# Moving the selector and value copies, splitting one context load and reordering the routing of a fused expert and attention kernel

### What does this kernel compute?

```python
x = x + _L0_xattn_ref(_layernorm(x, axis=-1), ctx_2048)      # blockwise fp8 product with the context
x = x + _L0_ffn_ref(_layernorm(x, axis=-1), gate, gate_up, down)   # 64 experts, top 4 of a softmax router
x = x + _L1_xattn_ref(_layernorm(x, axis=-1), ctx_2048, ctx_2048)  # causal attention, keys = values = context
x = x + _L1_ffn_ref(_layernorm(x, axis=-1), w1, b1, ln_g, ln_b, w2, b2)   # ternary weights, int8 activations
```

### Which lines change?

It has five parts. In the routing stage, VectorE normalises batch 0 and takes its block scales between the steps that make the context's scales, and the context's steps for batches 1 and 2 are done in the first turn. The third of four table steps (`tabulate(2)`) gets its one-hot places from VectorE instead of GpSimd, and ScalarE spreads its tokens a turn earlier. The second load of the context becomes four loads between the stores of expert results. The selector and the values are written by ScalarE, one piece after each of eight experts (52 to 59), and the fills around them (`shift_b` and the ones beside the values) by GpSimd between the fetches for experts 58 to 62. `make_values` between `gather(0)` and `gather(1)` is gone.

```diff
-            sp.dma_start(ctx_c.rearrange("p (t d) -> p t d", t=TILES), ...).then_inc(sem("ctx_again"), 16)
-            with sp.Fori(CTX_TURN, KEY_TURN) as turn:
-                for u in range(UNROLL):
-                    store_rows(turn * UNROLL + u - LEAD, u + LEAD)
+            for s in range(CTX_TURN * UNROLL + LEAD, KEY_TURN * UNROLL + LEAD):
+                if s % 2 == 0 and (s - LEAD) // 2 - UNROLL < BATCH:
+                    b = (s - LEAD) // 2 - UNROLL
+                    if b == 0:
+                        sp.wait_ge(sem("y_done"), CTX_FREE)
+                    sp.dma_start(ctx_c[:, b * TPB * D:(b + 1) * TPB * D].rearrange("p (t d) -> p t d", t=TPB),
+                                 ctx_in[b].rearrange("(j p) d -> p j d", p=P)).then_inc(sem("ctx_again"), 16)
+                store_rows(s - 2 * LEAD, s)
...
+                if e == EXPERTS - 6:
+                    pool.wait_ge(sem("y_done"), VALUE_FREE)
+                    pool.memset(shift_b, 0.0).then_inc(made, 1)
+                if e > EXPERTS - 6 and e < EXPERTS - 1:
+                    vb = VA[e - EXPERTS + 5].rearrange("p (r c) -> p r c", c=VCOLS)
+                    pool.memset(vb[:, :, HD:VCOLS], 1.0).then_inc(made, 1)
...
             gather(0)
-            make_values()
             gather(1)
...
+                if i == 0:
+                    scale_ctx(1)
+                    scale_ctx(2)
...
+                if i == BATCH - 1:
+                    spread_tokens(BATCH - 2)
...
-            with act.Fori(SUM_TURN + 1, EXPERTS // UNROLL) as turn:
-                for u in range(UNROLL):
-                    for lag, step in enumerate(STEPS):
-                        step(turn * UNROLL + (u - lag), (u - lag) % UNROLL, True)
+            def value_part(n):
+                if n == 0:
+                    act.wait_ge(sem("y_done"), VALUE_FREE)
+                    act.wait_ge(sem("values_made"), HEADS_MADE)
+                if n < 4:
+                    act.copy(SEL.rearrange("p (h q) -> p h q", h=HEADS)[:, 4 * n:4 * n + 4, :],
+                             head_of[:, 4 * n:4 * n + 4].unsqueeze(2).to_broadcast([P, 4, P]))
+                else:
+                    b = n - 4
+                    act.copy(VA[b].rearrange("p (r c) -> p r c", c=VCOLS)[:, :, 0:HD],
+                             ctx_c[:, b * TPB * D:(b + 1) * TPB * D].rearrange("p (r d) -> p r d", d=HD))
+            for s in range(KEYS_LATE, EXPERTS):
+                for lag, step in enumerate(STEPS):
+                    step(s - lag, s - lag, True)
+                if s in range(KEYS_LATE + 4, KEYS_LATE + 12):
+                    value_part(s - KEYS_LATE - 4)
...
+            def locate(b, j):
+                dve.tensor_tensor(places[b % 2][:, j], iota_s[:].unsqueeze(1).to_broadcast([P, TOPK, SLOTS]),
+                                  rank[:, b * TPB + j, :].unsqueeze(2).to_broadcast([P, TOPK, SLOTS]), ALU.is_equal) \
+                    .then_inc(sem("last_places"), 1)
...
+                if b == BATCH - 2:
+                    dve.wait_ge(sem("table_step"), b - 1)
+                    for j in range(TPB):
+                        locate(b, j)
...
+            normalize(0)
+            dve.wait_ge(sem("cmax_turned"), 1)
...
+            block_scales()
+            dve.wait_ge(sem("cmax_spread"), 1)
```

More of the change, by code:

```diff
@@ L52 @@
 VCOLS = 32
-SELECTED = 1 + P // HEADS + 2
+HEADS_MADE = 1 + P // HEADS
 LATE = (48, 57, 64)
@@ L488, in _ @@
                     store_rows(s - 2 * LEAD, s)
-            sp.wait_ge(sem("y_done"), CTX_FREE)
-            sp.dma_start(ctx_c.rearrange("p (t d) -> p t d", t=TILES),
-                         ctx_in.rearrange("b (j p) d -> p (b j) d", p=P)).then_inc(sem("ctx_again"), 16)
-            with sp.Fori(CTX_TURN, KEY_TURN) as turn:
-                for u in range(UNROLL):
-                    store_rows(turn * UNROLL + u - LEAD, u + LEAD)
+            for s in range(CTX_TURN * UNROLL + LEAD, KEY_TURN * UNROLL + LEAD):
[6 more added lines that the diff above has]
+                store_rows(s - 2 * LEAD, s)
             for s in range(KEY_TURN * UNROLL, EXPERTS + LEAD):
@@ L590, in _ @@
                 b = i - 2
-                if b >= 2:
-                    pool.wait_ge(sem("table_step"), b - 1)
-                if b < BATCH - 1:
+                if b < BATCH - 2:
                     pool.wait_ge(sem("ranks_summed"), b + 1)
@@ L619, in late_keys @@
                 if n == 0:
-                    pool.wait_ge(sem("ctx_again"), 16)
+                    pool.wait_ge(sem("ctx_again"), 16 * BATCH)
                     pool.wait_ge(sem("kT_copied"), UNROLL * (b - 1))
@@ L655, in _ @@
                                        pattern=[[-1, HEADS]], channel_multiplier=1).then_inc(made, 1)
+                if e == EXPERTS - 6:
[4 more added lines that the diff above has]
+                    pool.memset(vb[:, :, HD:VCOLS], 1.0).then_inc(made, 1)
                 if e >= KEYS_LATE and e % 2 == 1:
                     late_keys(2, (e - KEYS_LATE) // 2)
-            pool.wait_ge(sem("y_done"), VALUE_FREE)
             for n in range(8):
                 late_keys(3, n)
[L662 to L672, removed]
             pool.wait_ge(sem("flag_ready"), 1)
@@ L871, in tabulate @@
                     pe.wait_ge(sem("tokens_spread"), (1 + TPB) * (b + 1) if not last(b) else (1 + TPB) * b + 2 * (j + 1))
-                    if b < BATCH - 1:
+                    if b < BATCH - 2:
                         pe.wait_ge(sem("places_made"), TPB * b + j + 1)
                     else:
-                        pe.wait_ge(sem("last_places"), j + 1)
+                        pe.wait_ge(sem("last_places"), TPB * (b - BATCH + 2) + j + 1)
                     for k in range(TOPK):
@@ L1072, in turned_scores @@
                 qt, heads = UNITS[u]
-                if b == 0 and u == 0:
-                    pe.wait_ge(sem("values_made"), SELECTED)
                 if u in (0, 4):
@@ L1094, in weigh_values @@
                 if u == 0:
-                    pe.wait_ge(sem("values_made"), SELECTED + 2 * (b + 1))
+                    pe.wait_ge(sem("values_made"), HEADS_MADE + 2 + b)
                 if u in (0, 4) and b * TPB + qt >= 1:
@@ L1254, in _ @@
                     act.copy(wqT, bf(bank[1][:, 0:256])).then_inc(sem("wqT_copied"), 1)
-                if i + 1 < BATCH:
-                    scale_ctx(i + 1)
+                if i == 1:
+                    scale_ctx(3)
                 if 1 <= i < BATCH:
@@ L1281, in _ @@
                     .then_inc(sem("logits_copied"), 1)
-            spread_tokens(BATCH - 2)
             act.wait_ge(sem("table_step"), BATCH - 2)
@@ L1330, in key_parts @@
                 if n == 0:
-                    act.wait_ge(sem("ctx_again"), 16)
+                    act.wait_ge(sem("ctx_again"), 16 * BATCH)
                     ins = act.copy(Kv[:, :, 0, :], k4)
@@ L1409, in copy_shift @@
                 if b == 0:
-                    act.wait_ge(sem("values_made"), SELECTED)
+                    act.wait_ge(sem("values_made"), HEADS_MADE + 1)
                 if b >= 1:
@@ L1556, in _ @@
             then(dve.reciprocal(rstd[:], rstd[:]))
[L1557 to L1564, removed]
             def steps(v, m):
@@ L1584, in normalize, with block_scales @@
                 later(ins)
-            def block_scales(b):
+            def block_scales():
                 dve.wait_ge(sem("dve_chain"), seq[0])
@@ L1591, in block_scales, with block_products @@
                 dve.reciprocal(xrec[:], xsafe[:]).then_inc(sem("xrec_ready"), 1)
+            def block_products(b):
                 for j in range(TPB):
@@ L1684, in place_last @@
                     dve.wait_ge(sem("table_step"), b - 1)
-                dve.tensor_tensor(places[b % 2][:, j], iota_s[:].unsqueeze(1).to_broadcast([P, TOPK, SLOTS]),
-                                  rank[:, t, :].unsqueeze(2).to_broadcast([P, TOPK, SLOTS]), ALU.is_equal) \
-                    .then_inc(sem("last_places"), 1)
+                locate(b, j)
             def weigh_choices():
@@ L1693, in weigh_choices @@
                 dve.tensor_scalar(nmax[:], top8[:, :, 0], -1.0, None, ALU.mult).then_inc(sem("nmax_ready"), 1)
+            normalize(0)
+            dve.wait_ge(sem("cmax_turned"), 1)
+            then(dve.tensor_reduce(cmax1[:], bank[0][0:TILES * KB, 0:P], AX.X, ALU.max))
+            dve.tensor_copy(cmaxb[:], cmax1[:].to_broadcast([TILES * KB, P])).then_inc(sem("cmaxb_ready"), 1)
+            block_scales()
+            dve.wait_ge(sem("cmax_spread"), 1)
+            then(dve.tensor_scalar(wsafe[:], bank[0][:, P:P + TILES * KB], 1e-6, None, ALU.max))
+            then(dve.reciprocal(wrec[:], wsafe[:]))
+            dve.tensor_scalar(wrec[:], wrec[:], FP8_MAX, None, ALU.mult).then_inc(sem("wrec_ready"), 1)
+            then(dve.tensor_scalar(wsafe[:], wsafe[:], 1.0 / FP8_MAX, None, ALU.mult))
+            block_products(0)
             ctx_steps(0)
@@ L1698, in _ @@
                     add_products(i - 1)
```

(16 more changed lines are left out.)

### What does the profiler show before the change?

The page is one execution under the profiler, slowest core; times in us unless marked ns, Lnnn a source line. Parts: engine busy times, 40 slices in busy tenths (PEclk is TensorE's granted clock), DMA queues, the critical chain, the costliest instruction groups (busy, mean ns, idle before and its releaser), DMA issues. The chain is left out here.

```text
span 392.4 us, 7852 instructions
## 1 busy us (share of the span) xinstructions
PE 255.8 (65%) x2655; PEld 208.1 (53%) x2655; DVE 276.1 (70%) x762; ACT 209.8 (53%) x454; POOL 186.0 (47%) x203
## 2 busy tenths in 40 slices
PE   0024467759979999996033598868888787571613
PEld 0013456658868999875033386636666564450302
DVE  3768998523435575984775847789897888859773
ACT  1135443844436666445030556369859965958562
POOL 2222265468877778896883797910401131051000
PEclk9999999999999999999556589968999999885556
DMA  7999999714585694442235202100000000000000
GB/s 259 310 306 284 281 319 293 205 49 118 149 244 153 195 299 130 115 118 79 81 76 205 84 26 82 29 1 3 2 2 27 2 2 30 2 0 0 27 1 28
DMA packets 33064, 45.28 MB, mean 115 GB/s; under 512 B 3200, under 2 KB 29056, under 8 KB 33024
## 3 DMA queue, kind: packets, MB, share of 16 engines
q1 hardware_dynamic: 28416, 34.28, 30.3%
q0 software_dynamic: 4608, 10.49, 9.5%
HBM read 36.37 MB, written 8.39 MB: 114 GB/s over the span
## 5 line engine op out<-in xcount | busy, mean ns | idle before, releaser
L607 POOL DMA_INDIRECT xe<-token_rows,ids x64 | 65.2, 1019 | 25.4 <-issue 21.3
L918 PE MATMUL bank<-xeT,arena 128*96 128x96 f32 x512 | 55.9, 254 | 0.0
L918 PEld LDWEIGHTS bank<-xeT,arena 128*96 128x96 f32 x512 | 50.7, 170 | 0.1
L1744 DVE TENSOR_TENSOR hTe<-sg,bank 96x96 f32<-96x96 f32 x64 | 15.9, 249 | 40.4 <-PE bank L928 34.6
L1083 PE MATMUL bank<-arena 96*128 96x128 bf16 x192 | 34.4, 233 | 11.6 <-ACT arena L1405 11.1
L699 POOL DMA_INDIRECT arena<-expert_rows,slot x32 | 32.9, 1029 | 17.8 <-issue 11.3
L928 PE MATMUL bank<-arena,hTe 96*96 96x256 f32 x128 | 39.1, 388 | 1.1 <-DVE ye L1753 1.1
L1943 DVE TENSOR_REDUCE snm<-bank 128x2 f32<-128x512 f32 (+1 forms) x48 | 31.9, 688 | 10.9 <-PE bank L1058 10.2
L1057 PE MATMUL bank<-arena 96*128 96x128 bf16 (+1 forms) x128 | 26.7, 281 | 15.3 <-DVE snm L1943 8.0
L1085 PE MATMUL bank<-arena 128*128 128x128 bf16 x192 | 34.3, 232 | 0.0
L1405 ACT ACTIVATE arena<-bank 128x512 f32<-128x512 f32 x48 | 27.6, 595 | 11.9 <-PE bank L1087 10.3
(11 more groups left out here) (260 smaller groups left out, 706.4 us busy)
## 6 DMA issues: line engine op xcount, KB each, us to landing
arena<-in_L_ffn_gate_up_proj SPq DMA_DIRECT2D x6, 1536.0 KB, 17.2
expert_rows<-ye SPq DMA_DIRECT2D x64, 96.0 KB
arena<-in_L_ffn_down_proj SPq DMA_DIRECT2D x6, 768.0 KB, 16.9
arena<-in_ctx SPq DMA_DIRECT2D x2, 1024.0 KB, 7.9
arena<-in_L_ffn_w SPq DMA_DIRECT2D x4, 512.0 KB, 6.6
arena<-in_L_ffn_gate_up_proj SPq DMA_DIRECT2D x1, 1728.0 KB, 10.0
arena<-in_L_ffn_gate_up_proj SPq DMA_DIRECT2D x1, 1344.0 KB, 10.7
x<-in_x SPq DMA_DIRECT2D x1, 1024.0 KB, 5.8
```

The costliest lines, as they stand in the source:

```text
L607: pool.indirect_dma_start(out=xe[0:SLOTS, e % XBUF, :], out_offset=None, in_=xn_rows, in_offset=bass.IndirectOffsetOnAxis(ap=ids[:, e:e + ...
L918: ins = pe.matmul(bank[2 + u % 2][0:INTER, half * SLOTS:(half + 1) * SLOTS], arena[:, bass.ds(e * EW + (2 * k + half) * INTER, INTER)], xe ...
```

### How fast was the old version?

| what | value |
|---|---|
| time, median of 3 runs | 394.58 us (394.39 to 396.13) |
| profiled execution's own time | 394.31 us |
| its span | 392.4 us |
| busy share: PE, DVE, ACT, POOL | 65%, 70%, 53%, 47% |
| granted TensorE clock, 90 to 170 us | 1.00 |
| granted TensorE clock, 180 to 212 us | 0.63 |
| PE busy, 90 to 170 us | 76.9 of 80 us |
| DVE busy, 30 to 66 us | 32.9 of 36 us |

### Did it help?

The edit saved 1.0% of the run time.

The changed kernel takes 391.67 us (median of 20 runs, 389.45 to 399.63); the kernel before, timed beside it, takes 395.08 us (median of 20 runs, 393.9 to 398.12). The ratio is 0.9898, with a 95% interval from 0.9872 to 0.9923: about 4 us faster. The ratio leaves disturbed runs out on both sides, so it is not quite the quotient of the medians. The profiled execution took 389.78 us with a span of 388.0 us, against 394.31 us and 392.4 us.

What follows compares the result with a forecast made beforehand. Three stages were taken to bound the kernel in turn: routing, experts and gathers. Gains of 1.0 + 2.0 - 2.2 + 6.9 = 7.7 us from 394.6 gave 386.9 us, 8 times in 10 between 383.0 and 390.5.

Steps and rivals of the forecast that it cites:

- I count all 6.9 us: Gathers: with GpSimd's selector and values block gone between the gathers, VectorE's earlier work moves up too, gaining 6.9 us.
- Routing, 1.0 us forecast: Routing: ids come sooner, but the first fetch also needs the fourth row store, so only about 1.0 us counts.
- Context in four loads, 2.0 us forecast: Experts: four loads between the stores give back most of TensorE's 2.44 us stand for a fetch, 2 us gained.
- The five fills among the last fetches, 2.2 us forecast: Experts: GpSimd's five fills take 2.4 us before the already late last fetch, with nothing hiding them, adding 2.2 us.
- the forecast's two terms there: Experts: 2.0 us gained by four context loads, against 2.2 us added by GpSimd's five fills.
- The shift should reach the end: Behind the gathers: order is fixed and every batch hangs on batch 1's addition, so its 6.9 us gain carries through.

### Why was the prediction wrong?

The forecast was 386.9 us, 7.7 us faster, in a range from 383.0 to 390.5 us; the kernel takes 391.67 us against 395.08 us, ratio 0.9898 (0.9872 to 0.9923), about 4 us faster. The direction was right, the size was not. The main cause of the gain is the one that was named: GpSimd no longer makes the selector and the values between the two gathers. With that part alone undone, and routing and context loads left as changed, the kernel takes 395.46 us, a ratio of 1.0018 (0.9980 to 1.0056) to the kernel before; and the stretch from the first gather to VectorE's addition of batch 1 takes 29.1 us with the block and 24.9 us without it.

In the two profiles the end moved up by 4.4 us: 1.9 us at the first fetch, minus 0.8 us in the stage of the experts, 4.1 us in the gathers, and minus 0.8 us behind them. The forecast's terms for the same stretches were 1.0, minus 0.2, 6.9 and 0 us, so the gathers hold 2.8 of the 3.3 us that are missing.

- **The step that failed: "I count all 6.9 us" of the block**, on the ground that VectorE's earlier work moves up with it. The stretch became shorter by 4.1 us, not by 6.9. The second gather did follow the first, and started 6.7 us sooner after it. The larger part of the rest, 1.9 us, was lost between the second gather's last row and the addition, to a collision. The addition of batch 0 releases four loads of the feed-forward's parameters. In the kernel before they were issued at 202 us. They ran beside the second gather there too, with a DMA share of 1.02 from 206 to 208 us, but its last row was issued only at 209.46 us, when they were nearly through (0.56 from 210 to 212 us), and landed in 2.8 us. In the changed kernel they are issued at 197.7 us, the second half of the gather is issued from 198.4 to 202.3 us into DMA engines that are busy for 0.81 to 1.02 of the time, and its last row takes 4.4 us to land. With these loads moved behind batch 1 it lands in 2.8 us again and the stretch takes 23.0 us. The Trainium skill's page "Trainium Kernel Development and Optimization", section "Key Constraints", says that transfers issued from the SP, ACT and POOL queues run on the same 16 DMA engines and interleave. This trace agrees: loads from SyncE's queue delayed rows that GpSimd asked for, by 1.6 us.
- **Most of the other 0.9 us of the block** went into an order that the forecast had not followed: the second gather's second half may start only when VectorE has added the second half of batch 0. That addition moved up by only 3.6 us, counted from the first gather. Formerly GpSimd came to its second half 3.3 us after the addition's end; now GpSimd stands there, 0.95 us in the changed kernel and 1.47 us in the kernels with the loads moved, and the eight rows of the second gather are issued over 10.2 us instead of 9.5 us.
- **Routing, 1.0 us forecast: not contradicted, not clear of noise.** The ids came 5.8 us sooner, and the first fetch only 1.9 us in the profile, because it waited for the fourth row store, which landed at 78.0 us instead of 78.6 us behind the expert weights. Over six kernels with the new order it came 0.9 us sooner than over two with the old one, but the six spread over 2.1 us. With the old order alone put back the kernel takes 392.58 us, 0.9 us more, and the intervals of the ratios overlap.
- **Context in four loads, 2.0 us forecast: borne out by one comparison, not by the others.** With one load again and all else as changed the kernel takes 394.34 us, 2.7 us more, and the stage of the experts 2.2 us more. But only 0.5 us of that had come about by the fetch for expert 56; the rest came at the stage's end, where GpSimd's fills were slower too. And in the two kernels that have the four loads and no fills among the last fetches, the stage took 97.5 and 98.1 us against 98.6 us before: 0.4 to 1.1 us less, not 2.0. So it is not shown that TensorE's stand of 2.44 us was carried to the end, as the forecast had it.
- **The five fills among the last fetches, 2.2 us forecast: right for GpSimd's list, incomplete for TensorE.** The fetches for experts 56 to 63 took 16.4 us instead of 13.8 us, and 14.0 us and 13.4 us in two kernels with the fills moved behind the last keys. What the forecast had left out is TensorE: it stood 1.92 us for a fetch, its granted clock then read 0.57 in the stretch from 168 to 172 us, where it had read 1.00 before, and eight products of an expert took 1.49 us there instead of 0.84 us. The stage of the experts, from the first fetch to the last result, took 99.4 us instead of 98.6 us, when the forecast's two terms there came to plus 0.2 us.
- **"The shift should reach the end": nearly.** 5.2 us of shift at the addition of batch 1 became 4.4 us at the end of the profile. The stretch between took 177.0 to 178.9 us in eight profiles of this kernel and its variants, so the 0.8 us may be no more than that spread.
- **With the parameter loads and the fills both out of the way** the kernel takes 387.24 us, ratio 0.9783 (0.9735 to 0.9831), clearly less than the changed kernel. That this is close to the forecast's 386.9 us is partly luck: the forecast had already taken off 2.2 us for the fills, and its sum without them is 9.9 us, 384.7 us. In this kernel's profile the end moved up by 7.3 us: 0.8 us at the first fetch, 0.4 us in the stage of the experts, 6.1 us in the gathers. So the collision is most of what the 6.9 us lacked, and most of what is then still missing is 1.6 us of the context's 2.0 us.
- **What stays open:** the parts don't add up. Undone one at a time, the values cost 1.2% of the time, the single context load 0.8% and the old routing 0.4%, together 2.4%; undone all together, which is the kernel before, they cost 1.0%. The same gap shows with the values alone undone: routing and the four loads are then left, which the forecast counted with 3.0 us, and by the interval of the ratio they gained at most 0.2%, 0.8 us. The stage of the experts took 97.5 to 102.3 us in these profiles, and TensorE ran out of fetched rows at different places; the parts may well interact there, but no run here isolates how. Each of these stretches was read in one execution per kernel, and these executions took from 3.3 us less to 1.3 us more than their kernel's median, so a difference of 1 us in one stretch alone shows little.

### What carries over to other kernels?

Before a block's whole time is counted as gain, follow the order behind it: what the earlier finish releases (here 1.7 MB of loads) and whether that then runs beside the next thing on the path. An engine that another one feeds a few buffers ahead is free only while the lead lasts: work put into the last turns of the feeding list can lengthen the stage. Here, between the two kernels with the parameter loads moved, fills that put 3.2 us into the last eight fetches made the stage 2.5 us longer. And two changes that each look right do not add up by themselves: undo the parts one at a time and compare the sum with the whole. A shorter chain of computation gains only down to the next thing that its consumer waits for, here the landing of a store.

### What did the hardware show that was not expected?

The granted clock that the profile reports did not always fit the lengths of TensorE's products. In the changed kernel's routing stage it read 0.50 from 66 us to about 86 us; in the kernel before it read 1.00 from the start to 180 us. The stretches of the changed kernel, then one of the kernel before (columns: stretch, length, busy time of PE, PEld, DVE, ACT and POOL with their instructions, granted clock, DMA share, GB/s):

```profile
64.00:66.00 2.00, 0.84 (x4) 0.40 (x4) 1.90 (x6) 1.60 (x5) 0.00 (x0) 1.00 1.11 180
66.00:70.00 4.00, 3.96 (x32) 3.99 (x33) 3.10 (x15) 1.77 (x6) 0.00 (x0) 0.50 1.08 337
...
82.00:86.00 4.00, 3.50 (x21) 3.24 (x22) 0.25 (x1) 1.20 (x4) 3.09 (x4) 0.50 0.27 81
86.00:88.00 2.00, 2.00 (x20) 1.87 (x19) 0.28 (x2) 0.79 (x3) 1.47 (x2) 0.87 0.31 88
...
86.00:88.00 2.00, 2.00 (x15) 2.00 (x15) 0.25 (x1) 0.57 (x2) 1.50 (x2) 1.00 0.25 68
```

Eight products of an expert, two groups of the changed kernel and then one of the kernel before:

```profile
85.03 1.49 PE L910 MATMUL bank<-xeT,arena 128*96 128x96 f32 x8
...
86.58 0.84 PE L910 MATMUL bank<-xeT,arena 128*96 128x96 f32 x8
...
88.63 1.49 PE L918 MATMUL bank<-xeT,arena 128*96 128x96 f32 x8
```

The same eight products took 1.49 us in the changed kernel up to about 86 us, where the clock read 0.50, the lower level of 1.2 GHz, and 0.84 us behind it. In the kernel before they also took 1.49 us, up to about 90 us, although the clock read 1.00 there; so did the first experts of the six other kernels, of which five read 1.00 there too. So the first experts ran slowly with either order, and the changed kernel's reading of 0.50 there shows no cost of the change.

The Trainium skill's page "TensorE: Matmul & The Clock Gate", section "The HAM clock gate", says that the clock is gated by how busy the engine has been recently. A fall in the kernel with the five fills moved alone fits that: after TensorE had stood 2.55 us for a fetch, up to 169.96 us, the clock read 0.50 from 172 to 176 us, and 0.99 in the next 4 us, and the eight products took 1.49 us from 170.33 us and 0.84 us again from 176.91 us. A stand does not always bring a fall: in the kernel before TensorE stood 2.44 us up to 112.77 us, having been busy throughout the 10 us up to 110 us, and the next eight products took 0.84 us.

A cast on VectorE took 3.33 us beside GpSimd's fills and copies in the kernel before, and 0.29 us in the changed kernel. The row of before:

```profile
192.80 3.33 DVE L1913 CAST arena<-arena 128x256 bf16<-128x256 f32 x1
```

and that of the changed kernel:

```profile
191.75 0.29 DVE L1937 CAST arena<-arena 128x256 bf16<-128x256 f32 x1
```

The copy of the selector by GpSimd ran from 193.25 to 195.15 us in the kernel before. The Trainium skill's page "SBUF — State Buffer", section "Who interferes with whom", states that VectorE and GpSimd share a port pair that is locked for a whole instruction. The trace agrees so far as the cast is slow only with the block there, also in the kernel with the block put back (3.33 us again). It does not show the whole of it: the cast lasted to 196.13 us, longer than any one GpSimd instruction beside it, and two casts of the same size later in the block took 0.30 us.
